# Graph attention on one core: PE expands queries two steps ahead, sums first within a place

**Profile.** The page is one execution under the profiler, slowest core; times in us unless marked ns, Lnnn a source line. Parts: engine busy times, 40 slices in busy tenths (PEclk is TensorE's granted clock), DMA queues, the critical chain, the costliest instruction groups (busy, mean ns, idle before and its releaser), DMA issues. The chain is left out here.

```text
span 1333.4 us, 22649 instructions
## 1 busy us (share of the span) xinstructions
PE 1157.4 (87%) x6837; PEld 915.4 (69%) x6837; DVE 1064.6 (80%) x2561; ACT 797.3 (60%) x2506; POOL 931.8 (70%) x875
## 2 busy tenths in 40 slices
PE   7999778767777777677778999999999999999998
PEld 3545555545555555455445888998989989999998
DVE  7848999989989898898998899968776555656555
ACT  1266988886877778687775456655433444434442
POOL 3267777777777777777774687877855666767764
PEclk9999999999999999999999999999999999999999
DMA  7488887778777777778743020010000000000002
GB/s 232 145 257 257 279 240 233 214 234 230 227 234 218 230 222 232 223 228 233 223 138 101 18 63 29 29 46 9 16 22 3 24 9 17 24 1 17 1 13 85
DMA packets 74078, 175.29 MB, mean 131 GB/s; under 512 B 11516, under 2 KB 36667, under 8 KB 73961
## 3 DMA queue, kind: packets, MB, share of 16 engines
q0 software_dynamic: 37632, 124.28, 32.5%
q1 hardware_dynamic: 34657, 48.25, 11.1%
q10 hardware_dynamic: 1672, 1.33, 0.3%
HBM read 159.91 MB, written 13.91 MB: 130 GB/s over the span
## 5 line engine op out<-in xcount | busy, mean ns | idle before, releaser
L696 POOL DMA_INDIRECT ring<-kv_rows,k_srcI x464 | 469.9, 1013 | 160.0 <-issue 130.1
L763 ACT ACTIVATE ring<-ring 128x64 f32<-128x64 f32 x1800 | 435.8, 335 | 0.9
L1334 POOL TENSOR_TENSOR wm<-k_gf,wm 128x512 fp32r<-128x512 f32 (+2 forms) x224 | 259.2, 1161 | 139.2 <-DVE wm L1843 139.2
L1437 ACT ACTIVATE k_gf<-psF,k_scT 128x512 f32<-128x512 f32 (+2 forms) x224 | 161.8, 724 | 248.9 <-PE psF L1612 245.5
L1843 DVE CAST wm<-k_gf 128x512 fp32r<-128x512 f32 (+2 forms) x224 | 161.5, 729 | 149.5 <-ACT k_gf L1437 149.4
L827 PE MATMUL psA<-ring,oh 128*128 128x260 f32 x912 | 242.0, 389 | 2.2 <-DVE k_acc L1038 1.5
L795 PE MATMUL psQ<-k_q,ohT 128*128 x1392 | 196.2, 277 | 27.1 <-DVE ohT L897 26.3
L1004 DVE TENSOR_TENSOR prod<-psQ,ring 128x512 f32<-128x512 f32 x232 | 157.0, 677 | 37.4 <-DMA ring<-kv_rows,k_srcI 36.8
L827 PEld LDWEIGHTS psA<-ring,oh 128*128 128x128 f32 x912 | 157.4, 193 | 21.7 <-ACT ring L763 3.2
L795 PEld LDWEIGHTS psQ<-k_q,ohT 128*128 128x128 bf16 x1392 | 118.6, 98 | 63.9 <-issue 35.6
L1044 DVE TENSOR_REDUCE alpha<-prod 128x8 f32<-128x512 f32 x232 | 155.5, 670 | 0.2
(11 more groups left out here) (289 smaller groups left out, 2534.6 us busy)
## 6 DMA issues: line engine op xcount, KB each, us to landing
ohT<-step_destinations SPq DMA_DIRECT2D x29, 512.0 KB, 5.8
ring<-kv_rows,k_srcI POOLq DMA_INDIRECT x464, 3.9
kv_rows<-kvst SPq DMA_DIRECT2D x25, 260.0 KB, 2.1
we<-in_L_ffn_W SPq DMA_DIRECT2D x16, 256.0 KB, 2.8
residual<-qst SPq DMA_DIRECT2D x25, 128.0 KB, 3.5
xs<-in_x SPq DMA_DIRECT2D x2, 1024.0 KB, 8.7
resin<-residual SPq DMA_DIRECT2D x4, 512.0 KB, 4.6
we<-in_L_ffn_Wo SPq DMA_DIRECT2D x8, 256.0 KB, 2.9
```

The lines of the kernel that those rows point to most:

```text
L696: nc.gpsimd.indirect_dma_start(out=ring[:, LT * (j % CP) + k, j // CP:j // CP + 2, :].rearrange("p t e -> p (t e)"), out_offset=None, in_= ...
L763: last = nc.scalar.activation(row[:, 0:D], row[:, 0:D], ACT.Copy, scale=row[:, D:HW_])
L1334: nc.gpsimd.tensor_tensor(low[:, i % 2, m, 0:w], gf[:, n % 4, 0:w], high[:, i % 2, m, 0:w], ALU.subtract).then_inc(s_gl, 1)
L1437: nc.scalar.activation(gf[:, n % 4, 0:cols(g)], ps, ACT.Relu, bias=bias, scale=scale).then_inc(s_ev, 1)
```

**Timings so far.**

- median of 3 runs: 1330.62 us (1330.42 to 1335.44)
- the profiled execution, its own time: 1335.02 us
- its span in the trace: 1333.4 us
- granted TensorE clock, mean: 0.996
- PE busy: 1157.4 us, 87%
- VectorE (DVE) busy: 1064.6 us, 80%
- GpSimd (POOL) busy: 931.8 us, 70%
- ScalarE (ACT) busy: 797.3 us, 60%

**Computes.**

```python
x = x + _L0_gnn_ref(_layernorm(x, axis=-1), edge_index, ...)
x = x + _L0_ffn_ref(_layernorm(x, axis=-1)[None], ...)[0]
# within _L0_gnn_ref, the edge stage:
qi = q[dst]
kj = k[src]
vj = v[src]
alpha = jnp.sum(qi * kj, axis=-1) / jnp.sqrt(jnp.float32(D))
m = jax.ops.segment_max(alpha, dst, num_segments=n)
ex = jnp.exp(alpha - m[dst])
denom = jax.ops.segment_sum(ex, dst, num_segments=n)
a = ex / (denom[dst] + 1e-16)
out = jax.ops.segment_sum(a[..., None] * vj, dst, num_segments=n)
```

**Patch.** PE's walk through the places changes. Two expansions are issued ahead of the first place. Within a place the sums and the maximum's piece of the place before come first, then the expansion for two steps on, then the query product. VectorE builds the next chunk's one-hot matrix at the second step of a chunk (`jj == 1`), not at the seventh.

```diff
+AHEAD = 2
...
             for t in range(QEARLY):
                 project(t)
 
+            for n in range(AHEAD):
+                expand(0, n, True)
+
             def at(i, j, fresh):
 
-                if live(i, j, fresh):
-                    expand(i, j, fresh)
-                if fresh and QEARLY + j < NB:
-                    project(QEARLY + j)
                 if j > 0:
                     rest(i, j - 1, fresh)
                 elif not fresh:
                     rest(i - 1, RING - 1, False)
+                ahead = RING * i + j + AHEAD
+                if ahead < STEPS:
+                    expand(ahead // RING, ahead % RING, ahead < RING)
+                if fresh and QEARLY + j < NB:
+                    project(QEARLY + j)
...
                 if now:
                     maximum(i, j, 1)
-                if jj == 6 and live(i, j, fresh, -CP):
+                if jj == 1 and live(i, j, fresh, -CP):
                     build(2 * i + (q + 1) // 2, cc + 1, (q + 1) % CR)
```

**Estimate beforehand.** The prediction took GpSimd's gathers to bound the edge stage. With 0 us in the steady state, 1.3 us for expansions plus 1 for the late load minus 1 for earlier sums gave +1.3 us: 1332 us, range 1326 to 1338.

**After the run.** The edit cost 1.6% of the run time.

The changed kernel takes 1353.39 us (median of 8 runs, 1348.14 to 1355.63) against 1331.34 us before (8 runs, 1330.42 to 1335.44): a ratio of 1.0155, 95% interval 1.0137 to 1.0172. It is slower by 22 us. The profiled execution took 1353.02 us, its span is 1351.4 us against 1333.4, so the two traces show 18.0 us of it.

The account below looks back on a forecast made before the run.

Parts of the forecast that it names:

- GpSimd's gathers pace the edge stage: Edge stage: GpSimd's 464 indirect gathers, 469.9 us busy plus 160.0 us idle before them, set about 2.6 us a step.
- no product waits for its expansion: Edge stage, VectorE's products: 36.8 of 37.4 us of large waits are for a landing gather, none for the query expansion.
- The build only changes its place, so the even part changes by 0 us: Steady edge stage: the 734 ns one-hot build on VectorE moves without adding or removing work, so 0 us.
- The load of the one-hot matrix comes about 1 us late: First round, chunk 2: build wanted at step 9, near 115, but its load lands near 116; about 1 us of stall.
- The first round loses 1.3 us to the two expansions ahead and gains 1 us from earlier sums: First round: two expansions delay query work 2 x 0.66 = 1.3 us; sums about 0.7 us earlier save GpSimd perhaps 1 us.
- GpSimd's waits of 6.7 and 7.7 us belong to the first round: Faster case: GpSimd's first-round waits for products and sums vanish nearly whole, about 1322 us; over 0.5% faster given 0.10.
- a late matrix at every chunk: Slower case: one-hot matrix 1 us late in each of 29 chunks, about 1360 us; over 0.5% slower given 0.13.

**Why the change made the kernel slower, and where the prediction was wrong.**

The main cause is the move of the one-hot build to the second step of a chunk. Moved alone, with PE's order untouched, it took the kernel from 1331.67 to 1352.96 us, as much as the whole change (1353.39 us). GpSimd's indirect gathers set the pace of the edge stage, and the build lengthens a gather that it meets. From the early place it does more harm: with it moved alone the 464 gathers took 483.9 us instead of 469.9, and the longest took 2.14 us, against 1.89 before. The test of this was to put a reduction of 0.67 us in the build's place, with PE's order as before. Then the early place cost 5.1 us over the late one (1329.42 against 1324.34 us), where with the real build it cost 21.3 us. So some 16 us of the 21 by the medians, 11 us by the spans of the profiled executions, hang on the kind of instruction and not on its time or its place. The growth of the gathers' own busy time that goes away is 11.2 us (14.0 less 2.8), in step with the spans; whether the further 5 us of the medians are the same effect or spread between runs stays open. The reduction was not tried within the full changed kernel, whose gathers grew by 8.4 us.

Only a part of the growth lies in the gathers that overlap a build. Counted as time over 946 ns in each gather, these held 14.3 us before and 18.8 us with the build moved alone. The gathers that overlap no build but a one-hot compare (by which VectorE makes the matrix for a step's sums) held 15.4 and 24.4 us. The early build met the ninth of a chunk's sixteen gathers in 21 of 29 chunks. The twelfth was then held by a compare in 15 chunks, against 9 before and 2 with the reduction in the early place. So a gather that is held up also changes which compares the later ones meet. This second step is read from the traces; no run tests it by itself.

Beside the early build, the reordering of PE added and gave back about equal parts. Putting the query product ahead of the sums and the chain's piece again gained 6.8 us (1346.56 us): behind them, in the first round, PE waits for inputs of the maximum's chain that ScalarE makes (2.28 us for `stc` at one place, 2.03 us for `fx` at another) while ScalarE's next work waits for the query product. The expansions ahead and the sums first, taken together with the early build, were worth 6.4 us (1352.96 to 1346.56 us). The gathers were busy for 477.7 us there, 6.2 us less than with the build moved alone; why the order of PE spares them was not pulled apart. The three differences, +21.3, -6.4 and +6.8 us, follow one chain of kernels from before to after, so that they add up proves nothing, and in another order they are others. With expansions ahead and sums first but the build left at the seventh step, the kernel took 1377.88 us: PE then waits for the build with everything behind it, 65.3 us in 21 waits between 200 and 680 us. With the product behind them as well it took 1392.67 us. So the early build costs 21 us in the kernel before, and saves 31 to 39 us once PE runs two steps ahead.

The prediction, 1332 us within 1326 to 1338, was wrong. Its steps:

- *GpSimd's gathers pace the edge stage, and no product waits for its expansion.* Right. In the changed kernel 48.1 of the 48.3 us ahead of the products are waits for gathers; the last gather starts 16.9 us later and the span grew by 18.0; PE's 26.3 us of waiting for the one-hot matrix went away for nothing.
- *The build only changes its place, so the even part changes by 0 us.* This is the step that failed. It took the mean gather of 1013 ns as a fixed cost of GpSimd's. The kernel is 22 us slower, and in the even part the delay of the gathers still grows. The trace before already spoke against a fixed cost: a gather's median there is 946 ns and its longest 1892, and the 67 ns between mean and median are 31 us over 464 gathers, on the engine that was held to set the pace. Of the 30 gathers that overlap a build before, 28 were long. Once that is asked, a moved build is a moved collision. In the changed kernel the gathers grew by 8.4 us.
- *The load of the one-hot matrix comes about 1 us late.* The mechanism was right and the size too small: VectorE stood 2.70 us for the load at the tenth step and 1.17 us for the next at the eighteenth, 3.9 us together, where about 1 us had been put down for the first alone.
- *The first round loses 1.3 us to the two expansions ahead and gains 1 us from earlier sums.* Both parts are too small. The product was counted as 1.3 us later; that it now stands behind waits of a chain that ScalarE feeds was not followed, and this costs 6.8 us. The gathers were 7.0 us late by step 24, and 3.1 us with the product first again. Over the whole kernel the other part gives 6.4 us back, so the reordering beside the early build comes to about 0.4 us, next to the 0.3 us of the forecast. That is luck: two parts of some 6 us cancel.
- *GpSimd's waits of 6.7 and 7.7 us belong to the first round; if they vanish, the kernel takes 1322 us.* The two numbers are sums over 100 to 690 us. Only 5.9 us of them lie before 180 us, and from 175 us on it is 29 waits of at most 0.3 us, the time that also stands between two gathers without a wait. So this case was counted too large. The waits for products grew to 16.5 us instead.
- *The strongest slower case was a late matrix at every chunk.* It did not occur: only two loads of 29 were late.

**What to carry to other kernels.**

Where an engine that makes descriptors sets the pace, its mean against its median shows what its neighbours do to it: look which of VectorE's instructions the long ones overlap before calling a move on VectorE free. An instruction that holds such a gather up is worth placing, or replacing by a kind that does not, for more than its own time. And when work is reordered in one engine's queue, follow what each piece behind a wait feeds: here a product behind a chain's piece closed a loop with the engine that made the piece's input.

**What the runs showed of the hardware.**

A gather of 0.946 us has two moments at which VectorE can hold it. From the starts and ends in the trace of the kernel before: of 50 gathers in which a one-hot compare (`TENSOR_TENSOR`, f32, two inputs in SBUF, 0.41 us) was running 0.11 to 0.17 us after the gather's start, 46 ended 0.82 us after the compare's end; of 27 such with a build (`TENSOR_SCALAR`, bf16, 0.73 us), 26 did. A compare running 0.80 to 0.86 us after the start held none of 67. A build running then did hold the gather: with the build moved alone, 7 gathers ended 0.12 us after the build's end. The score products, which read PSUM, covered the first moment 128 times and the reductions 105 times, and none of those gathers ended 0.82 us behind them. Nor did any of 36 gathers whose first moment fell under the reduction put in the build's place.

The Trainium skill, "SBUF — State Buffer", section "Who interferes with whom", gives the mechanism: VectorE and GpSimd share one pair of SBUF ports; a VectorE instruction in a 2-port mode holds the pair whole, one with two SBUF inputs takes only its read side, and a reduction does not contend on trn2. The traces agree in this: the build holds a gather at both moments, the compare only at the first, the reduction at neither (0.67 us in the build's place, gathers 460.0 us against 483.9). That the build runs in a 2-port mode no run here shows. The same section has `tensor_tensor` not stalling a transfer that GpSimd issues, the reason marked as inferred; for the indirect gathers here the 46 of 50 say otherwise. The same page, section "A bandwidth-pool intuition that's wrong (but worth ruling out)", puts a blocked transfer's end at about 115 ns after VectorE's; here it is 0.12 us when the second moment is hit and 0.82 us when the first is.

With expansions two steps ahead, sums first and the late build (1377.88 us), PE stood 3.10 us for the build in one chunk, and the granted clock of 400 to 500 us was 0.89, against 0.98 before. It was 1.00 from 439.8 to 443.1 us, nearly all of it the wait, and 0.52 from 443.2 to 446.0 us, the lower of the two levels (1.2 and 2.4 GHz). There six expansion matmuls took 1.36 us and four sums 1.94 us. From 446.8 to 450.0 us it was 1.00 again, and they took 0.83 and 1.04 us. What this added to that kernel's loss was not measured by itself.
